# Layer-0 attention of a two-layer cross-attention block: a second score pass with the keys on partitions, in place of turning the probabilities

## The diff under test

A head now has 4 units of 256 keys by 512 queries. A first score pass (`max_scores0`) with 3 stacked parts (96 rows) serves the row maxima only; it runs one group ahead, in two PSUM banks, and group 0's pass sits inside the projection of the queries. The negated maxima of a group are turned, split in h and l, and packed by DMA as two more rows of qp, against two rows of ones in kp. The second pass (`scores0`, 98 rows) gives scores less maximum with the keys on partitions. ScalarE takes the exponential twice, as f32 and in the matmul type; GpSimd (units 0 to 2) or VectorE (unit 3) subtracts one from the other. The value product is two matmuls a chunk, with V's h and l parts and a column of ones in one operand of 97 columns; ScalarE copies the l rows and the sum out, VectorE adds h and l. The sums go through DRAM and back to be inverted and spread, and GpSimd scales a group's output one group later. Group loops are unrolled. The diff, cut to its core:

```diff
+                def pack_max(g):
+                    wait(nm_lo, b * KV0 + g + 1)
+                    for j in range(R0):
+                        for r, row in ((0, nmh), (1, nml)):
+                            sp.dma_start(qp[NK0 + r:NK0 + r + 1, g % 2, j, :].bitcast(F32), row[j:j + 1, :].bitcast(F32)).then_inc(m_packed[g % 2], 16)
+                def store_sum(g, j):
+                    wait(low0_out, head0(b, g, j) + 1)
+                    sp.dma_start(sum0s[ds(b, 1), g, j * T:(j + 1) * T], low0[VW - 1:VW, j % 2, :]).then_inc(sum0_stored[j % 2], 16)
+                def load_sums(g):
+                    wait(sum0_stored[0], sum0_count(b, g, 2))
+                    wait(sum0_stored[1], sum0_count(b, g, 3))
+                    sp.dma_start(sum0[:, :], sum0s[ds(b, 1), g, :].rearrange("a (p n) -> (a p) n", p=P)).then_inc(sum0_landed, 16)
+                def store_inverses(g):
+                    wait(inv0_done, b * KV0 + g + 1)
+                    sp.dma_start(inv0s[ds(b, 1), g, :].rearrange("a (p n) -> (a p) n", p=P), inv0[:, :]).then_inc(inv0_stored, 16)
+                def load_inverses(g):
+                    wait(inv0_stored, b * (KV0 * 16) + (g + 1) * 16)
+                    if g > 0:
+                        wait(act0_done, b * KV0 + g)
+                    for j in range(R0):
+                        sp.dma_start(rb0[j * HD0:(j + 1) * HD0, :],
+                                     inv0s[ds(b, 1), g, j * T:(j + 1) * T].to_broadcast([HD0, T])).then_inc(rb0_landed, 16)
...
+        def turned0(i):
+            return i + i // 3 if i < 12 else GT
...
+                def max_scores0(g, i):
+                    j, t = i // TT, i % TT
+                    if t == 0:
+                        pe.wait_ge(q_packed[g % 2][j], b * (KV0 // 2 * 48) + (g // 2 + 1) * 48)
+                        if j == 0:
+                            pe.wait_ge(k_packed[g % 2], b * (KV0 // 2 * 48) + (g // 2 + 1) * 48)
+                            if g == 0:
+                                wait_acc(A_Q0 + 2)
+                            else:
+                                pe.wait_ge(nm_lo, b * KV0 + g)
+                    pe.wait_ge(mx0_done, b * NT0 + (g * GT + i + 1))
+                    for half in range(2):
+                        mm = pe.matmul(ps[:, SB0 + half, :], qp[0:NK0, g % 2, j, t * P:(t + 1) * P],
+                                       kp[0:NK0, g % 3, half * 512:(half + 1) * 512], start=True, stop=True)
+                    mm.then_inc(s0_ready, 1)
+                def turn_max0(g):
+                    pe.wait_ge(mx0_done, b * NT0 + (g * GT + GT + 1))
+                    for t in range(TT):
+                        tr = pe.transpose(ps[0:R0, SB0, t * P:(t + 1) * P], nm0[:, t, :], ident[:, :])
+                    tr.then_inc(nm_turned, 1)
...
                         w = slice(c * P, (c + 1) * P)
                         mm = mm3(ps[:, g, :], gh[:, g % 2, w], gl[:, g % 2, w], xh[:, c, :], xl[:, c, :], c == 0, c == DC - 1)
-                    mm.then_inc(g_used, 1)
+                        if c == DC - 1:
+                            mm.then_inc(g_used, 1)
+                        if 2 <= g < 6 and c % 2 == 1:
+                            max_scores0(0, (g - 2) * 4 + c // 2)
+                    if g == 5:
+                        turn_max0(0)
...
+                def scores0(g, j, u):
+                    n = tile0(b, g, j, u)
+                    if j == 0 and u == 0:
+                        pe.wait_ge(m_packed[g % 2], b * (KV0 // 2 * 128) + (g // 2 + 1) * 128)
+                    pe.wait_ge(exp0_done, n + GT + 1)
+                    if u == 1:
+                        pe.wait_ge(lo0_dve, head0(b, g, j) + (H0 + 1))
+                    for i in range(2):
+                        c = 2 * u + i
+                        mm = pe.matmul(ps[:, st_bank(u) + i, :], kp[0:NK0 + 2, g % 3, c * P:(c + 1) * P],
+                                       qp[0:NK0 + 2, g % 2, j, :], start=True, stop=True)
+                    mm.then_inc(st_ready, 1)
+                def pv0(g, j, u):
+                    if u == 0:
+                        pe.wait_ge(o0_free, head0(b, g, j) + (H0 + 1))
+                        if j == 0:
+                            pe.wait_ge(vw_ready, b * KV0 + g + 1)
+                    if u < UT - 1:
+                        pe.wait_ge(lo0_pool, pool0(b, g, j, u) + (NACC + 1))
+                    else:
+                        pe.wait_ge(lo0_dve, head0(b, g, j) + (H0 + 2))
+                    for i in range(2):
+                        c, m = 2 * u + i, slice(i * T, (i + 1) * T)
+                        pe.matmul(ps[0:VW, OB0[j % 2], :], vw[:, g % 2, c, 0:VW], ph0[:, u, m], start=c == 0, stop=False)
+                        mm = pe.matmul(ps[0:VW, OB0[j % 2], :], vw[:, g % 2, c, 0:VW], pl0[:, u, m], start=False, stop=c == C0 - 1)
+                    mm.then_inc(pv0_done, 1)
+                wait_acc(A_Q0 + 8)
+                pe.wait_ge(vw_ready, b * KV0 + 1)
+                pending = []
+                for g in range(KV0):
+                    more = g + 1 < KV0
+                    for i in range(GT):
+                        if more and i < 12:
+                            max_scores0(g + 1, turned0(i))
+                        scores0(g, i // UT, i % UT)
+                        pending.append((g, i // UT, i % UT))
                         if len(pending) > LAG0:
                             pv0(*pending.pop(0))
+                        if more and i < 12 and i % 3 == 2:
+                            max_scores0(g + 1, turned0(i) + 1)
+                        if more and i == 12:
+                            turn_max0(g + 1)
+                for step in pending:
+                    pv0(*step)
...
+                def split_max0(g):
+                    sc.wait_ge(nm_turned, b * KV0 + g + 1)
+                    hi(nmh[:, :], ps[0:R0, SB0, :]).then_inc(nm_hi, 1)
...
+                def exp0(g, j, u):
+                    n = tile0(b, g, j, u)
+                    k = st_bank(u)
+                    s = ps[:, k:k + 2, :].rearrange("p a n -> p (a n)")
+                    sc.wait_ge(st_ready, n + 1)
+                    sc.wait_ge(pv0_done, n + 1)
+                    if u < UT - 1:
+                        sc.activation(e0[:, u, :], s, ACT.Exp)
+                        sc.activation(ph0[:, u, :], s, ACT.Exp).then_inc(exp0_done, 1)
+                    else:
+                        sc.activation(ph0[:, u, :], s, ACT.Exp)
+                        sc.activation(s, s, ACT.Exp).then_inc(exp0_done, 1)
+                def low_out0(g, j):
+                    sc.wait_ge(pv0_done, tile0(b, g, j, UT - 1) + (1 + UT))
+                    sc.wait_ge(sum0_stored[j % 2], sum0_count(b, g, j) - 16)
+                    sc.copy(low0[VR:VW, j % 2, :], ps[VR:VW, OB0[j % 2], :]).then_inc(low0_out, 1)
...
+                for g in range(KV0):
+                    for i in range(GT):
+                        exp0(g, i // UT, i % UT)
+                        if i == UT - 1 and g > 0:
+                            low_out0(g - 1, R0 - 1)
+                        elif i % UT == UT - 1 and i > UT:
+                            low_out0(g, i // UT - 1)
+                        if i == 13 and g + 1 < KV0:
...
+                def lo0(g, j, u):
+                    po.wait_ge(exp0_done, tile0(b, g, j, u) + (GT + 3))
+                    lo(pl0[:, u, :], e0[:, u, :], ph0[:, u, :]).then_inc(lo0_pool, 1)
+                def scale0(g):
+                    po.wait_ge(rb0_landed, b * (KV0 * 64) + (g + 1) * 64)
+                    po.tensor_tensor(act[:, g, :], act[:, g, :], rb0[:, :], ALU.mult).then_inc(act0_done, 1)
...
+                def max0(g, i):
+                    j, t = i // TT, i % TT
+                    v.wait_ge(s0_ready, b * NT0 + (g * GT + i + 1))
+                    v.tensor_reduce(nm0[:, t, j:j + 1], ps[:, SB0:SB0 + 2, :].rearrange("p a n -> p (a n)"), X, ALU.max,
+                                    negate=True).then_inc(mx0_done, 1)
+                def split_max0(g):
+                    v.wait_ge(nm_hi, b * KV0 + g + 1)
+                    lo(nml[:, :], ps[0:R0, SB0, :], nmh[:, :]).then_inc(nm_lo, 1)
...
+                def lo0(g, j):
+                    k = st_bank(UT - 1)
+                    v.wait_ge(exp0_done, tile0(b, g, j, UT - 1) + (GT + 3))
+                    lo(pl0[:, UT - 1, :], ps[:, k:k + 2, :].rearrange("p a n -> p (a n)"), ph0[:, UT - 1, :]).then_inc(lo0_dve, 1)
+                def fold0(g, j):
+                    v.wait_ge(low0_out, head0(b, g, j) + 1)
+                    v.tensor_tensor(act[j * HD0:(j + 1) * HD0, g, :], ps[0:HD0, OB0[j % 2], :], low0[VR:VR + HD0, j % 2, :],
+                                    ALU.add).then_inc(o0_free, 1)
+                def invert0(g):
+                    v.wait_ge(sum0_landed, b * (KV0 * 16) + (g + 1) * 16)
+                    v.reciprocal(inv0[:, :], sum0[:, :]).then_inc(inv0_done, 1)
+                for g in range(KV0):
```

(163 more changed lines are left out.)

202 lines of the change are left out of this document (57 added, 145 removed).

## What the kernel has to compute

```python
x = _rmsnorm(hidden_states, ln_w)
q = jnp.einsum('bqd,hd->bqh', x, wq).reshape(B, Qlen, N_HEADS, HEAD_DIM)
k = jnp.einsum('bkd,hd->bkh', encoder_hidden_states, wk).reshape(B, Klen, N_KV_HEADS, HEAD_DIM)
v = jnp.einsum('bkd,hd->bkh', encoder_hidden_states, wv).reshape(B, Klen, N_KV_HEADS, HEAD_DIM)
...
k = jnp.repeat(k, N_REP, axis=1)
v = jnp.repeat(v, N_REP, axis=1)
scores = jnp.einsum('bhqd,bhkd->bhqk', q, k) / np.sqrt(HEAD_DIM).astype(np.float32)
attn = jax.nn.softmax(scores.astype(jnp.float32), axis=-1).astype(q.dtype)
out = jnp.einsum('bhqk,bhkd->bhqd', attn, v)
out = out.transpose(0, 2, 1, 3).reshape(B, Qlen, HIDDEN)
return jnp.einsum('bqh,dh->bqd', out, wo)
```

## Baseline

| what | number |
|---|---|
| time, median of 3 | 3896.27 us |
| the profiled execution, span | 3893.2 us |
| busy: TensorE, VectorE, ScalarE, GpSimd | 96%, 56%, 48%, 18% |
| layer-0 attention of batch 0, first score matmul to first matmul of the output projection | 111.10 to 481.27 us |
| VectorE subtraction of a 128x512 chunk out of PSUM (pl), mean | 685 ns |
| ScalarE copy of a 128x512 chunk out of PSUM (ph), issue to issue when back to back | 0.49 us |
| DMA of 64 KB into qp: in the issuing queue, and from issue to landing | 0.59 us, 2.0 us |

### Profiler output for the unedited kernel

The page is one execution under the profiler, slowest core; times in us unless marked ns, Lnnn a source line. Parts: engine busy times, 40 slices in busy tenths (PEclk is TensorE's granted clock), DMA queues, the critical chain, the costliest instruction groups (busy, mean ns, idle before and its releaser), DMA issues.

```text
span 3893.2 us, 55744 instructions
## 1 busy us (share of the span) xinstructions
PE 3725.6 (96%) x18944; PEld 3034.1 (78%) x18944; DVE 2198.8 (56%) x2716; ACT 1866.7 (48%) x2999; POOL 695.7 (18%) x341
## 2 busy tenths in 40 slices
PE   8999999899999999999889999998999999999998
PEld 7788888787787787787777888887877877877876
DVE  4788842256455455455547888423564554554555
ACT  3677731345355354354236777313553553543542
POOL 5000063200200200201240000632002002002012
PEclk9999999999999999999999999999999999999999
DMA  5111142500201111100251111414002111111002
GB/s 169 41 35 32 40 145 68 171 17 22 82 29 38 55 33 51 43 28 22 66 179 42 35 32 37 148 65 173 17 24 81 33 38 52 33 52 42 28 22 76
DMA packets 182891, 233.40 MB, mean 60 GB/s; under 512 B 15185, under 2 KB 123729, under 8 KB 182609
## 3 DMA queue, kind: packets, MB, share of 16 engines
q1 hardware_dynamic: 182608, 229.80, 18.5%
HBM read 179.41 MB, written 33.55 MB: 55 GB/s over the span
## 4 chain that ended last, share of the span: by engine, by line
issue 63%; PE 22%; POOL 14%; DVE 1%; ACT 0%; POOLq 0%; DVEq 0%; ACTq 0%
POOL gl L1172 8%; PE ps L667 5%; PE ps L544 4%; PE ps L546 4%; PE ps L545 4%; POOL qwl L1172 4%; PE ps L652 3%; POOL cl L1172 2%; POOL x L1225 0%; PE ps L610 0%; DVE pl L1272 0%; POOL rstd L1186 0%; ACT ph L945 0%; PE ps L696 0%; DVE nmax L1368 0%
## 5 line engine op out<-in xcount | busy, mean ns | idle before, releaser
L945 ACT ACTIVATE ph<-ps 128x512 fp32r<-128x512 f32 x1280 | 757.1, 599 | 953.3 <-PE ps L667 953.2
L1272 DVE TENSOR_TENSOR pl<-ps,ph 128x512 fp32r<-128x512 f32 x1280 | 864.2, 685 | 472.4 <-ACT ph L945 472.1
L667 PEld LDWEIGHTS ps<-ident,e 128*128 128x128 f32 x5120 | 627.2, 141 | 182.3 <-ACT e L1010 24.9
L667 PE MATMUL ps<-ident,e 128*128 128x128 f32 x5120 | 756.5, 274 | 6.6 <-ACT e L1102 5.8
L1478 DVE TENSOR_REDUCE nmax<-ps 128x1 f32<-128x1536 f32 x256 | 449.9, 1758 | 378.3 <-PE ps L546 378.3
L1172 POOL TENSOR_TENSOR gl<-graw,gh 128x1024 fp32r<-128x1024 f32 (+1 forms) x204 | 420.5, 2062 | 1197.7 <-ACT gh L945 1197.6
L945 ACT ACTIVATE gh<-graw 128x1024 fp32r<-128x1024 f32 (+1 forms) x204 | 188.6, 925 | 681.7 <-PE ps L546 639.7
L1102 ACT ACTIVATE e<-ps,nmax 128x1536 f32<-128x1536 f32 x256 | 394.0, 1539 | 88.7 <-DVE nmax L1478 88.7
L1272 DVE TENSOR_TENSOR al<-act,ah 128x512 fp32r<-128x512 f32 x90 | 206.8, 2297 | 305.8 <-ACT ah L945 305.6
L1172 POOL TENSOR_TENSOR qwl<-qraw,qwh 128x1024 fp32r<-128x1024 f32 x64 | 152.5, 2382 | 1265.3 <-ACT qwh L945 1265.3
L544 PE MATMUL ps<-ph,v1h 128*128 128x512 f32 x768 | 336.1, 438 | 34.4 <-DVE pl L1272 29.7
(11 more groups left out here) (167 smaller groups left out, 5967.6 us busy)
## 6 DMA issues: line engine op xcount, KB each, us to landing
graw<-in_wo_dram SPq DMA_DIRECT2D x80, 512.0 KB, 3.3
qraw<-in_wq_dram SPq DMA_DIRECT2D x64, 512.0 KB, 4.1
craw<-in_ctxT_dram SPq DMA_DIRECT2D x32, 512.0 KB, 3.5
graw<-in_w_kv_dram SPq DMA_DIRECT2D x48, 256.0 KB, 2.6
graw<-in_wq_dram SPq DMA_DIRECT2D x16, 512.0 KB, 4.7
kp<-k0s SPq DMA_DIRECT2D x64, 128.0 KB, 2.6
qp<-qh SPq DMA_DIRECT2D x128, 64.0 KB, 2.0
qp<-ql SPq DMA_DIRECT2D x128, 64.0 KB, 2.0
```

What stands on the lines that cost most here:

```text
L667: tr = pe.transpose(ps[:, bank, t * P:(t + 1) * P], e[:, t, c * P:(c + 1) * P], ident[:, :])
L945: return sc.activation(o, i, ACT.Copy, scale=scale)
L1272: return v.tensor_tensor(o, i, h.bitcast(F32), ALU.subtract)
```

## Forecast, written ahead of the run

TensorE bounded layer-0 attention at 46 us a group; afterwards maxima, ScalarE-paced steps and packing give 43 us, 36 for the last: 337 us, 345 with moved matmuls. Saving 25 us a batch, 50 in all: 3846 us, range 3770 to 3900.

## Timing with the edit

The edit cost 2.6% of the run time.

The changed kernel takes 3997.29 us (median of 4 executions, 3989.68 to 3999.31) where the kernel before takes 3896.15 us (4 executions): a ratio of 1.0255, 95% interval 1.0241 to 1.0270, or 101 us slower. The profiled execution has a span of 3995.2 us.

What follows compares the result with a forecast made beforehand.

Steps and rivals of the forecast that it cites:

- 33 us for the maxima: Layer-0 attention group: maxima take about 1.95 us each, 31 us in 12 of 16 steps; lags behind VectorE's subtractions make 33.
- 8.4 us for the four of its 16 steps that have no maxima: Layer-0 attention group: the other four steps run at ScalarE's 2.1 us, 8.4 us.
- 1 to 2 us in which the packing holds up the next group: Group's end: last maximum is turned, split and packed by eight DMAs before the next group; 1 to 2 us exposed.
- The forecast of 31 us of TensorE's work a group: Layer-0 attention: 128 transposes and the broadcast go, 128 matmuls stay, so TensorE needs some 31 us a group.
- forecast 36 to 38: ScalarE in a group: 32 exponentials of about 1.1 us and five copies of 0.5 us, 36 to 38 us.
- forecast 33: GpSimd in a group: 12 subtractions of 2.4 us and some 4 us beside, about 33 us.
- forecast 27: VectorE in a group: 16 maxima of 1.21 us and about 8 us of other work.
- the two banks of the maxima: Layer-0 attention: with only two banks, matmuls (0.6 us), reduction (1.2 us) and handovers follow one another.
- 1.95 us a maximum: Layer-0 attention: matmuls, reduction and handovers of one maximum take about 1.95 us.
- the forecast's rival: TensorE's gaps drop its clock to 0.50: 61 us a group, about 4150 us, or 4000 for half the groups; slower: 0.19.
- the 8 us that were set for the 32 moved matmuls: Query projection: 32 matmuls moved into it add 8 us, taking the stage from 337 to 345 us.

## Afterwards

### Why the prediction was wrong

The forecast was 3846 us, faster by 50 us; the kernel takes 3997.29 us, slower by 101 us.

**The main cause.** TensorE and VectorE alternate over the two PSUM banks of the row maxima, and this alternation, with its waits, now sets a group's length, where TensorE's work did before (46.3 us a group of four heads). TensorE needs far less now, but 16 maxima a group come 2.05 us apart at best, and 3.77 us where VectorE's queue first waits for ScalarE's copy of a finished head. Freed of the wait for packed maxima and held at full clock by filling matmuls, a group still takes 47.0 us, of which the maxima take 36.8. Cutting the reduction alone from 1.22 us to 0.22 us, by reading 64 of 1024 keys, brings the kernel from 3997.29 to 3896.31 us, the time before (ratio 1.0000, 0.9990 to 1.0009).

**The step that failed.** The forecast summed a group as 33 us for the maxima, 8.4 us for the four of its 16 steps that have no maxima, at ScalarE's pace, and 1 to 2 us in which the packing holds up the next group: 43 us, 3 us less than before, with nothing for the clock. It measures 51.2 us: 36.8 us for the maxima, 10.1 us for the stretch without them, and 4.2 us for packing and clock together. Every term was too short, and together they miss by 8 us a group, more than twice the gain that was forecast. The 10.1 us run from the turning of one group's maxima to the first maximum of the next (318.12 to 328.22 us in the changed kernel), which again stands in VectorE's queue behind an addition that waits for ScalarE's copy. Stretch and packing overlap: with that addition one step later the first maximum comes 6.1 us after the turning (259.76 to 265.83 us), but the second still only after 15.0 us, against 15.9 us in the changed kernel, since it waits for the scores of the packed maxima.

**What was right.** TensorE bounded the stage before, and matmuls still follow one another after 0.23 us at full clock. The forecast of 31 us of TensorE's work a group is 128 matmuls at 0.24 us; it does not follow from 46 us less the 11 us of the transposes, which would leave 35. In the kernel without packing at full clock TensorE is busy for 42.4 us of a group, some 9 of them in 37 filling matmuls (an estimate at 0.24 us each), so some 33. ScalarE (33.5 us a group, forecast 36 to 38), GpSimd (30.4, forecast 33) and VectorE (27.8, forecast 27) have about the work that was forecast or less. It was also right that the two banks of the maxima, not any engine's sum, would set the pace.

**The alternation was sized too short.** The forecast had 1.95 us a maximum and 33 us for 16 with the lags behind the subtractions. It measures 2.05 us and 36.8 us, as the kernel without packing at full clock shows. The lag that was left out, twice some 1.7 us there, is VectorE's wait for ScalarE's copy, in front of maxima that are ready: moving the addition that waits for it one step later in VectorE's queue took 32 us off the kernel (3965.22 us).

**The packing of the maxima was sized short.** The "1 to 2 us exposed" of the forecast are 5.2 us of TensorE's wait, since the eight DMAs of 2 KB cost the issuing queue 0.6 us each, as much as DMAs of 64 KB. Their length was in the profile before; they were not added up. Net of what would have waited behind it, the wait and the slow matmuls right after it cost 3.4 us a group (14.8 us from the turning to the second pair of maximum matmuls, 11.4 without packing). With filling matmuls in the wait, so that the clock behind it is full, the same stretch is 13.6 us: so of the 3.4 us some 2.2 are packing, not far above the forecast, and 1.2 are clock.

**The clock was priced as a rival and left out of the sum.** It was 0.87 in a steady group. An estimate of what that costs in the changed kernel is 2 us of the 51.2: what 47.0 us at full clock without packing and 2.2 us of packing leave. Filling the waits with matmuls raised the clock to 0.93 without changing the time (3996.12 us), since the matmuls that were added ran partly at 0.50 and lost again what the faster ones behind the wait had gained. No kernel ran the packing at full clock throughout. The clock also decides what a repair is worth: leaving out the packing alone let the clock sink to 0.82 and the kernel went to 4036.35 us, and the same kernel with its waits filled ran at 1.00 and took 3941.69 us. That the forecast's rival, the clock at half for half of the groups, was put at 4000 us and the time came out at 3997 us is thus a coincidence: a mean of 0.87 between the levels 1.00 and 0.50 is about a quarter of the time at the lower one, and some 2 us of a group's 8 us miss.

**The beginning was sized too short.** The first group's maxima moved into the projection of the queries: the first scores with keys on partitions start at 124.2 us, where the stage began at 111.1 us before, 13 us instead of the 8 us that were set for the 32 moved matmuls. There too a maximum comes every 2.05 us.

**What stays open.** Why the steady groups of the changed kernel and of the one with filled waits are equally long to 0.1 us, at clocks of 0.87 and 0.93, is not shown beyond the gain and loss told above. With packing left out and the reduction short the kernel takes 3866.34 us, 0.8% faster than before; what keeps its groups at 42.0 us was read from waits only. The 12 us of the loss that lie outside the stage were not followed. A pass with more banks for the maxima was not tried: all eight are in use.

### What to carry to other kernels

A pass that is added only for a maximum is paid by its handovers, not by its matmuls: count reduction plus refill times the number of tiles, and whatever stands in the same queue before a reduction, and compare that with the stage's whole budget before counting the matmuls that go. Where the forecast gain (3 us a group here) is smaller than what the terms of the sum can be off by, it is no gain yet. Sum the issue time of a row of small DMAs as well as their landing. In a queue that runs in order, an instruction that waits for a slow engine belongs behind those that are ready, and a wait taken off one engine should be checked for what the idle TensorE's clock then does.

### What was not expected of the hardware

Taking a 5.2 us wait away from TensorE made the kernel 39 us slower (3997.29 to 4036.35 us): the granted clock of the stage fell from 0.87 to 0.82, though the longest wait of a matmul between 180 and 440 us was 2.7 us. Busy time by stretch in that kernel: TensorE was busy for 1.97 of 3 us at full clock, then for 1.87 of 3 us while the clock fell, and then it ran at 0.50.

```profile
294.00:297.00 3.00, 1.97 (x8) 1.17 (x8) 1.35 (x2) 2.95 (x5) 0.00 (x0) 1.00 0.00 1
297.00:300.00 3.00, 1.87 (x5) 1.19 (x6) 2.91 (x3) 0.54 (x1) 2.38 (x2) 0.74 0.22 46
300.00:303.00 3.00, 2.65 (x7) 1.39 (x5) 0.32 (x1) 1.94 (x2) 1.53 (x3) 0.50 0.09 22
```

Matmuls whose results are overwritten, put in this kernel's waits, held the stage's clock at 1.00 and were worth 95 us (4036.35 to 3941.69 us), though each of them costs time on TensorE. The Trainium skill ("TensorE: Matmul & The Clock Gate", "A second HAM failure mode: psum-queue depth-cycling") tells of a like case in a bf16 kernel: it cycles through PSUM banks, TensorE idles briefly between groups of matmuls, and the clock swings between its two levels. The trace agrees: 1.00, 0.74 and 0.50 in the three rows above.

A DMA of 2 KB from one partition to another holds the issuing queue for 0.59 us (median of 64), the same as one of 64 KB over 32 partitions.
